# Adjacency rows loaded in four transfers a tile instead of three, with part boundaries moved

## The diff under test

Each tile of 128 rows by 8192 columns is loaded in four transfers of 2048 columns (runs of 8192 bytes per partition, 1 MB) instead of three of 2736 or 2720 columns (10,944 or 10,880 bytes, 1.4 MB). `row_sb` has four double slots instead of three: 8 x 1024 columns instead of 6 x 1368. The last piece of the last tile goes in transfers of 1024, 512 and 512 columns instead of 1024, 1024 and 672. The steps at which the parts begin and end, the lags after them, the steps of x loads and of the final evictions are other constants; the loads of x for the residual (BACK_STEP) move from step 48.4 to 47.8, the last part's end from 38.6 to 38.4. The host lays `rows` out to match.

```diff
--- before.py
+++ after.py
@@ -34,18 +34,18 @@
 
 
 
-THIRDS = (2736, 2736, 2720)
-THIRD_FIRST = (0, 2736, 5472)
-END_WIDTHS = (512, 512, 336)
-PIECE = THIRDS[0] // 2
-ROW_SLOTS = 6
+FOURTHS = (2048, 2048, 2048, 2048)
+FOURTH_FIRST = (0, 2048, 4096, 6144)
+END_WIDTHS = (512, 256, 256)
+PIECE = FOURTHS[0] // 2
+ROW_SLOTS = 8
 LOADS, LOADS_OF, LOAD_STEP = [], [], []
 SUMMED = {"act": 0, "dve": 0}
 SUMS_END = []
 for _n in range(OTHERS):
-    _widths = [_w // 2 for _w in THIRDS for _ in range(2)]
+    _widths = [_w // 2 for _w in FOURTHS for _ in range(2)]
     if _n == OTHERS - 1:
-        _widths[4:] = [_w for _w in END_WIDTHS for _ in range(2)]
+        _widths[6:] = [_w for _w in END_WIDTHS for _ in range(2)]
     LOADS_OF.append(range(len(LOADS), len(LOADS) + len(_widths)))
     for _i, _w in enumerate(_widths):
         _engine = ("act", "dve")[_i % 2]
@@ -65,8 +65,8 @@
 LATE = 4
 LATE_FROM = OTHERS - LATE
 PARTS = ((0, 4), (4, 4), (8, 2), (10, 2), (12, 2), (14, 2))
-PART_BEGINS = (9.4, 19.7, 31.2, 32.9, 34.4, 37.3)
-PART_ENDS = (15.1, 29.1, 32.9, 34.8, 36.9, 38.6)
+PART_BEGINS = (9.9, 20.0, 31.3, 33.2, 35.0, 36.9)
+PART_ENDS = (15.7, 29.1, 33.1, 34.8, 36.9, 38.4)
 ON_TIME = 0.8
 
 
@@ -132,8 +132,8 @@
 PART_LAST = [max(c for c in range(len(CHUNKS)) if in_part(c, e)) for e in range(len(PARTS))]
 PART_STEP = [CHUNKS[c][0] for c in PART_LAST]
 
-TURN_LAG = (1.1, 0.3, 0.3, 0.2, 0.2, 0.8)
-POWER_LAG, SCALE_LAG, PRODUCT_LAG = 0.1, 0.2, 0.3
+TURN_LAG = (0.7, 0.2, 0.2, 0.2, 0.2, 0.6)
+POWER_LAG, SCALE_LAG, PRODUCT_LAG = 0.1, 0.2, 0.2
 TURN_STEP = [step + lag for step, lag in zip(PART_STEP, TURN_LAG)]
 
 
@@ -219,7 +219,7 @@
 GROUP_SLOTS = 4
 LATE_GROUPS = LATE // GROUP
 X_TILES = [range(n, n + GROUP) for n in [*range(LATE_FROM, OTHERS, GROUP), *range(0, LATE_FROM, GROUP)]]
-X_AHEAD = 2.2
+X_AHEAD = 2.3
 X_STEP = [X_TILES[i][0] - X_AHEAD for i in range(GROUPS)]
 STATS_STEP = [max(0, X_TILES[i][0] - X_AHEAD + 1.0) if i >= LATE_GROUPS else 0 for i in range(GROUPS)]
 NORM_STEP = [max(0, GROUP * (n // GROUP) - X_AHEAD + 1.7 + 0.2 * (n % GROUP)) for n in range(LATE_FROM)]
@@ -228,8 +228,8 @@
 OWN_X_STEP = [PART_ENDS[part_of(b * QUARTER_TILES)] - OWN_X_AHEAD[b] for b in range(QUARTERS)]
 OWN_STATS_STEP = [step + 1.0 for step in OWN_X_STEP]
 OWN_NORM_STEP = [OWN_X_STEP[m // QUARTER_TILES] + 1.5 + 0.1 * (m % QUARTER_TILES) for m in range(OWN_TILES)]
-EVICT_STEP = [44.5 + 0.1 * i for i in range(QUARTERS)]
-BACK_STEP = [48.4 + 0.1 * i for i in range(QUARTERS)]
+EVICT_STEP = [44.6 + 0.1 * i for i in range(QUARTERS)]
+BACK_STEP = [47.8 + 0.1 * i for i in range(QUARTERS)]
 BIAS_STEP = 44.0
 ADD_STEP = [48.5 + 0.1 * i for i in range(QUARTERS)]
 
...
@@ -442,14 +442,14 @@
                 if q >= END_FROM:
                     i = (q - END_FROM) // 2
                     wait_for_slot(sp, END_SLOT[i])
-                    source = rows[n, len(THIRDS) - 1, :, first - THIRD_FIRST[-1]:first - THIRD_FIRST[-1] + 2 * width]
+                    source = rows[n, len(FOURTHS) - 1, :, first - FOURTH_FIRST[-1]:first - FOURTH_FIRST[-1] + 2 * width]
                     sp.dma_start(slot(END_SLOT[i])[:, 0:2 * width], source).then_inc(end_loaded[i], 16)
                     return
                 if q >= ROW_SLOTS:
                     for before in LOADS[q - ROW_SLOTS:q - ROW_SLOTS + 2]:
                         sp.wait_ge(summed[before[3]], before[4])
-                third = max(i for i, at_column in enumerate(THIRD_FIRST) if at_column <= first)
-                source = rows[n, third, :, first - THIRD_FIRST[third]:first - THIRD_FIRST[third] + 2 * width]
+                fourth = max(i for i, at_column in enumerate(FOURTH_FIRST) if at_column <= first)
+                source = rows[n, fourth, :, first - FOURTH_FIRST[fourth]:first - FOURTH_FIRST[fourth] + 2 * width]
                 s = q // 2 % (ROW_SLOTS // 2)
                 sp.dma_start(row_sb[:, 2 * s:2 * s + 2, :].rearrange("p s c -> p (s c)")[:, 0:2 * width], source
                              ).then_inc(row_loaded[s], 16)
...
```

More of the change, by code:

```diff
@@ L271, in build_program @@
     nc = bass.Bass("TRN2", target_bir_lowering=False)
-    rows = nc.dram_tensor("rows", [OTHERS, len(THIRDS), T, 2 * PIECE], F32, kind="ExternalInput").ap()
+    rows = nc.dram_tensor("rows", [OTHERS, len(FOURTHS), T, 2 * PIECE], F32, kind="ExternalInput").ap()
     turned = nc.dram_tensor("turned", [len(CHUNKS), T, 2 * BANK], F32, kind="ExternalInput").ap()
@@ L872 @@
         by_row = np.concatenate([adj[own0 + OWN:], adj[:own0]]).reshape(OTHERS, T, N)
-        rows = np.zeros((OTHERS, len(THIRDS), T, 2 * PIECE), np.float32)
-        for third, (first, width) in enumerate(zip(THIRD_FIRST, THIRDS)):
-            rows[:, third, :, :width] = by_row[:, :, first:first + width]
+        rows = np.zeros((OTHERS, len(FOURTHS), T, 2 * PIECE), np.float32)
+        for fourth, (first, width) in enumerate(zip(FOURTH_FIRST, FOURTHS)):
+            rows[:, fourth, :, :width] = by_row[:, :, first:first + width]
         x_tiles = np.concatenate([x[own0 + OWN:], x[:own0]]).reshape(OTHERS, T, FD)
```

## The computation

```python
# x: 8192 x 256, adj: 8192 x 8192, W: 256 x 256, b: 256, all float32
def gnn(x, adj, W, b):
    deg = adj.sum(axis=1)
    dis = (deg + 1e-8) ** (-0.5)
    a_norm = dis[:, None] * adj * dis[None, :]
    return (a_norm @ x) @ W.T + b

h = jnp.maximum(_layernorm(x, axis=-1), 0.0)
out = x + gnn(h, adj, W, b)
```

## Where the time went without the edit

| | us |
|---|---|
| time, median of 3 runs | 698.34 (697.19 to 699.15) |
| the profiled execution's own time | 698.77 |
| its span, slowest core (core 7) | 697.4 |
| spans of the other working cores | 694.2, 694.3, 695.6 |
| TensorE busy | 527.3 (76%) |
| VectorE / ScalarE / GpSimd busy | 354.3 / 241.0 / 392.2 |
| DMA | 282.10 MB, mean 405 GB/s |

### One profiled run, no edit

How to read it: one execution, slowest core, us unless ns; L and a number is a source line. 1 busy time by engine, 2 the same in 40 slices (tenths; PEclk the granted TensorE clock), 3 DMA queues, 4 the chain that set the end, 5 groups by cost and what they waited for, 6 DMA issues and landing times.

```text
span 697.4 us, 6443 instructions; the slowest of 8 cores (669.3 to 697.4 us)
## 1 busy us (share of the span) xinstructions
PE 527.3 (76%) x1280; PEld 261.2 (37%) x1280; DVE 354.3 (51%) x548; ACT 241.0 (35%) x369; POOL 392.2 (56%) x386
## 2 busy tenths in 40 slices
PE   1768658655525598874876675999699999999997
PEld 0423223222212233331332232444244546566786
DVE  4454555433543374453543743855377656654643
ACT  1434334222223253333332332332234334444540
POOL 2633633778998944456667676548876663100005
PEclk9998888897866699989789897899889999999999
DMA  7999999999999999999999999999999999999994
GB/s 255 414 424 424 427 422 425 420 422 422 419 419 419 426 396 413 426 422 420 424 423 423 423 406 414 372 418 415 426 390 406 418 405 410 375 424 422 394 417 161
DMA packets 41223, 282.10 MB, mean 405 GB/s; under 512 B 4576, under 2 KB 4704, under 8 KB 18912
## 3 DMA queue, kind: packets, MB, share of 16 engines
q1 hardware_dynamic: 38304, 276.45, 96.1%
q10 hardware_dynamic: 2880, 5.24, 2.1%
HBM read 279.58 MB, written 2.10 MB: 404 GB/s over the span
## 4 chain that ended last, share of the span: by engine, by line
DMA 58%; PE 17%; DVE 12%; POOL 6%; issue 4%; SPq 1%; ACT 1%; DVEq 0%; POOLq 0%; ACTq 0%
DMA row_sb<-rows 50%; PE acc L512 11%; DMA at<-turned 7%; DVE sums L648 7%; POOL at_sum L772 6%; PE acc L554 3%; DVE parts L714 3%; PE acc L542 2%; ACT row_sb L586 1%; DVE at L761 1%; SPq L432 1%; ACT hd_own L616 0%; POOL dis_own L799 0%; DVE blocks L704 0%; DVE folded L708 0%
## 5 line engine op out<-in xcount | busy, mean ns | idle before, releaser
L512 PE MATMUL acc<-at,xs 128*128 128x512 f32 (+1 forms) x752 | 364.1, 645 | 146.7 <-ACT xs L592 146.7
L772 POOL TENSOR_TENSOR at_sum<-at_sum,at 128x512 f32<-128x512 f32 (+1 forms) x282 | 324.5, 1151 | 136.6 <-DMA at<-turned 105.3
L648 DVE TENSOR_REDUCE sums<-row_sb 128x1 f32<-128x1368 f32 x143 | 225.1, 1574 | 294.0 <-DMA row_sb<-rows 294.0
L586 ACT ACTIVATE row_sb<-row_sb 128x1368 f32<-128x1368 f32 x143 | 191.4, 1338 | 287.3 <-DMA row_sb<-rows 286.6
L512 PEld LDWEIGHTS acc<-at,xs 128*128 128x128 f32 x752 | 160.7, 218 | 345.5 <-issue 342.8
L512 PE MATMUL acc<-at,hd_own 128*128 128x512 f32 (+1 forms) x280 | 106.4, 532 | 2.3 <-ACT hd_own L616 2.3
L782 POOL TENSOR_TENSOR dis<-dis,mhalf 128x1 f32<-128x1 f32 x48 | 26.4, 549 | 108.3 <-DVE dis L653 108.3
L512 PEld LDWEIGHTS acc<-at,hd_own 128*128 128x128 f32 x280 | 52.9, 190 | 54.9 <-issue 53.0
L592 ACT ACTIVATE xs<-xs,dis 128x256 f32<-128x256 f32 x44 | 22.3, 508 | 107.0 <-POOL dis L782 107.0
L673 DVE TENSOR_SCALAR xs<-xs,mv,rstd 128x256 f32<-128x256 f32 x48 | 29.7, 623 | 2.9 <-POOL rstd L788 2.9
L788 POOL TENSOR_TENSOR rstd<-vare,mhalf 128x2 f32<-128x2 f32 x24 | 17.0, 708 | 21.2 <-DVE vare L668 21.2
(11 more groups left out here) (44 smaller groups left out, 117.1 us busy)
## 6 DMA issues: line engine op xcount, KB each, us to landing
row_sb<-rows SPq DMA_DIRECT2D x96, 1368.0 KB, 10.8
row_sb<-rows SPq DMA_DIRECT2D x47, 1360.0 KB, 11.9
at<-turned SPq DMA_DIRECT2D x64, 512.0 KB, 13.9
at<-turned SPq DMA_DIRECT2D x31, 1024.0 KB, 12.8
xs<-x_others ACTq DMA_DIRECT2D x20, 256.0 KB, 7.8
hd_own<-x_own SPq DMA_DIRECT2D x4, 512.0 KB, 12.5
at<-x_own SPq DMA_DIRECT2D x4, 512.0 KB, 12.1
out<-at SPq DMA_DIRECT2D x8, 256.0 KB, 2.1
```

The costliest lines, as they stand in the source:

```text
L512: last = pe.matmul(acc[h][a][:, at_column:at_column + T * CHUNKS[c][5]], scaled[:, h * T:(h + 1) * T], chunk_tile(c, j), start=(k == FIRST ...
L586: nc.scalar.activation(row_piece(q), row_piece(q), ACT.Copy, accum_out=row_sum(q)).then_inc(act_summed, 1)
L648: nc.vector.tensor_reduce(row_sum(q), row_piece(q), AX_X, ALU.add).then_inc(dve_summed, 1)
L772: nc.gpsimd.tensor_tensor(columns, columns, chunk_tile(c, j), ALU.add).then_inc(chunk_added, 1)
```

## On the chip

| | before | after |
|---|---|---|
| time, median of 4 runs, us | 698.61 (697.19 to 699.15) | 706.16 (705.65 to 706.58) |
| the profiled execution's own time, us | 698.77 | 705.94 |
| its span, slowest core, us | 697.4 | 704.5 |
| TensorE busy, us | 527.3 | 527.0 |
| VectorE / ScalarE busy, us | 354.3 / 241.0 | 352.8 / 253.8 |

The account below looks back on a forecast made before the run. The DMA queues bound the kernel up to about 570 us, then TensorE. Further transfers +2.5 us, part 5's earlier end -1 us and the deeper queue -1 us sum to +0.5 us: about 698.9 us, range 693 to 705.

Parts of the forecast that it names:

- the prediction's gain from the deeper queue: In the DMA queue: four slots keep 3 MB under way instead of 2.7 MB, filling some hollows, counted as -1 us.
- the end of a part moved 0.2 steps earlier: Part 5 ends 0.2 steps earlier, worth up to 2.9 us; with TensorE already 93% busy there, counted as -1 us.
- The price of the further transfers: On the DMA queues: 48 more transfers at 0.128 us cost at most 6.2 us; about half counted, +2.5 us.
- The load of x ahead of the last rows: At the end: one MB of x_back goes ahead of the last row pieces, 2.5 us, inside the slack.
- the slack at the end: Last hW ready at 681.0 us, its products begin near 686.8 us, so loads have 5.8 us of slack.
- The further time of the sums themselves: On ScalarE and VectorE: the extra sums fall into idle time; no cost counted.
- TensorE sets the end: From 572.15 us, when the own tiles are released, TensorE works without a break into the final products.

## Afterwards

### Why the prediction was wrong

The prediction gave 698.9 us (+0.5), range 693 to 705; the kernel took 706.16 us, and 698.61 us before the change.

**The main cause, which the prediction did not have.** VectorE does its work in a fixed order, and with the new load sizes and the new constants two of its long jobs come ahead of a row sum that could have gone first. The job is the turn of a part: once GpSimd has added up the part's own columns, VectorE transposes and folds the sum into the degrees of the own rows. It waits for GpSimd and then works 6 to 8 us; meanwhile no row piece is summed on VectorE, no row slot comes free, and SP, also in order, issues neither the next rows nor what is behind them. The DMA queue ran partly dry in two stretches (hollows): 311 GB/s from 450 to 460 us and 318 from 510 to 520, with 401 and 377 in the kernel before. The chunk of own columns that releases the fifth part's degrees landed 3.9 us later (566.60 us instead of 562.73), the turn behind it took longer by 1.5 us with ScalarE's scaling included, so the own products began at 577.57 us instead of 572.15. TensorE had waited 2.75 us for them, its granted clock was 0.60 between 577.57 and 581.00 us, and the first 16 products took 8.80 us instead of 7.10: 5.4 and 1.7 us make the 7.1 us of longer span.

A step is a place in the kernel's static order, one step to a tile of rows. With only the turns of the second and third part moved from steps 29.3 and 33.4 to 29.55 and 33.55, behind the sum of the second quarter (and ScalarE's scaling of the own tiles with them), the changed kernel ran at 415 and 412 GB/s in the two windows, the chunk landed at 562.97 us, the wait and the low clock behind it were gone, and it took 700.78 us, 1.0025 times the kernel before instead of 1.0107. So about 0.8%, 5.7 us of the 7.5, is the place of these two turns.

**The failed step: the prediction's gain from the deeper queue, "four slots keep 3 MB under way where three keep 2.7 MB, which should fill some hollows of the queue, -1 us".** The hollows grew instead, and the sum had no term for the order of the row sums and the turns. How much is under way on average does not help while the releasing engine stands still; what matters is which sum is the last ahead of the stop. With three loads a tile and the old steps VectorE had summed a third of the tile before the turn, with four only a quarter of it, and the load that is then held up comes earlier in SP's order, ahead of an x load and a chunk (before, these two had gone out by 507 us, and only the row load behind them stood until 515.57 us; in the changed kernel none of the three went out before 517.61 us). Four loads a tile in four slots with the old steps took 703.04 us (1.0060), hollows of 361 and 362 GB/s included. Three loads a tile with the new steps have the turn (29.3) ahead of the sum at 29.334: 239 GB/s from 440 to 460 us and 705.98 us; with that turn back at 29.4 this kernel took 703.09 us. Each half of the change thus makes hollows of its own, and 4.0 and 7.0 us do not add up to the 7.5 us of both. What the fourth slot is worth by itself was not measured.

**A second failed step: the end of a part moved 0.2 steps earlier, counted as -1 us.** The prediction read the landing at 562.7 us as that of the last chunk of own columns. It is the chunk of tiles 36 and 37, the last that the fifth part needs; three more follow, the last at 580.31 us. The constant that moves by 0.2 steps (38.6 to 38.4) is that of the sixth part, for whose turn TensorE waits in neither kernel. The fifth part's last chunk stands at step 37.2 and its turn at 37.4 in both, so the constants could not bring the own products forward, and the hollows put them back by 5.4 us. The constant sets a place in an order and not a time. The turns (29.3, 33.4) could have been laid against the new grid of sums (29.25, 29.5, 33.25, 33.5), which the diff and the code allowed.

**The price of the further transfers: half of 0.128 us each, +2.5 us.** About right in size, wrong in its unit. The price is one of packets: with each row load of two runs and not one transfer more, the rate between 100 and 240 us fell from 421 to 416 GB/s, as it did with twice the transfers. With each row load as two transfers, 20,592 further packets cost 12.7 us of packet time, 9.9 ns for each packet of an engine, and 7.85 us of time; the 7,344 of the change, scaled by number, come to an estimate of 2.8 us. The changed kernel with the later turns is 1.7 us (0.25%) slower than before.

**What held.** The load of x ahead of the last rows stays inside the slack at the end: the last hW is ready 4.4 us before its products start (5.8 us in the kernel before). The further time of the sums themselves (ScalarE 253.8 us busy instead of 241.0) does not show as a cost; their place among the turns does. And TensorE sets the end: its busy time is the same, and its 7.4 us of further idle time is the loss. Eight matmuls of 592 ns also moved behind TensorE's wait near 504 us for the scaled rows of x of tile 32; since the changed kernel with the later turns has the same order on TensorE as the changed kernel and took 5.4 us less, that is not the main cause.

**What stays open.** The hollow near 400 us, which all three kernels with four transfers a tile have (336 to 365 GB/s from 400 to 420 us, 409 before), was seen and not tried. The kernel before was not run with later turns, so it is not shown that they would leave its time as it is. Where the turns were moved, ScalarE's scaling of the own tiles moved along, and the shares of the two engines were not taken apart; in the changed kernel the queue's longest wait between 500 and 520 us was for VectorE (9.1 us; 4.6 us for ScalarE). Nor is the 0.36% taken apart by which the three-transfer kernel with new steps and the turn put back is still slower.

### What to carry to other kernels

Where engines run in a fixed order, look up, for each long job that waits on another engine, the last slot-releasing instruction ahead of it, and look it up again whenever the size of the loads changes: one constant moved by a tenth of a step cost 4.7 us here, more than the estimated 2.8 us of 19% more packets. A hollow in the DMA share is read back from the issuing queue (which wait) to the releasing engine (what it did instead), before the sizes of transfers are blamed. And a load split in more pieces pays by the packet, here 7 to 13 ns for each packet of an engine, whether the pieces are transfers or runs of one transfer.

### What the runs showed of the hardware

A row load of 10.7 KiB runs cut into 5.4 KiB runs within the same transfer lowered the rate between 100 and 240 us from 421 to 416 GB/s, and cutting it into two transfers did the same to 416: at these lengths the number of transfers as such had no price that could be seen beside that of the packets.

TensorE's granted clock stayed at 1.00 (2.4 GHz) behind an idle time of 0.87 us in the kernel before, and it was 0.60 (1.2 GHz for most of the stretch) over the 3.4 us behind one of 2.75 us in the changed kernel. The 16 matmuls that followed took 1.7 us longer there, so this wait cost more than its own length.

VectorE's small copies were slower while GpSimd added. The 16 copies of the fifth part's turn took 3.02 us with GpSimd idle and 4.78 us with GpSimd adding until 573.87 us, beside the first of them; the 16 copies of the second part's turn took 3.23 us with GpSimd idle from 447.39 us on, nearly from their start, and 7.07 us in the kernel before, where GpSimd added for most of them.
